# A mixture of experts computed densely, against shared experts dense and routed ones over blocks sorted by expert

### What does this kernel compute?

```python
def _L0_ffn_ref(x, gate_w, gate_b, sw1, sb1, sw2, sb2, rw1, rb1, rw2, rb2):
    B, S, D, F, O = (4, 512, 256, 1024, 256)
    E, NS, K = (4, 2, 2)
    weights = jax.nn.softmax(x @ gate_w + gate_b, axis=-1)
    topk_w, topk_i = jax.lax.top_k(weights, K)
    sh = jax.nn.relu(jnp.einsum('bsd,ndf->bsnf', x, sw1) + sb1)
    shared = (jnp.einsum('bsnf,nfo->bsno', sh, sw2) + sb2).sum(axis=2) / NS
    rh = jax.nn.relu(jnp.einsum('bsd,edf->bsef', x, rw1) + rb1)
    eo = jnp.einsum('bsef,efo->bseo', rh, rw2) + rb2
    gathered = jnp.take_along_axis(eo, topk_i[..., None], axis=2)
    routed = (gathered * topk_w[..., None]).sum(axis=2)
    return shared + routed
...
h = h + _L0_ffn_ref(_layernorm(h, axis=-1), ...)
```

### What was edited?

The first mixture becomes two stages. `shared_experts` keeps the dense form for the two shared experts alone; it also writes the normalised rows to memory, ranks each (token, choice) pair within its expert with two matmuls and a chain on VectorE, writes each pair's token number and probability into a table of 27 x 512 places (96 indirect transfers of 128 entries), and stores `Hs`. A place belongs to one expert's block; 12288 pairs fill 24 to 27 blocks, and empty places carry spare rows. `routed_experts` goes over all 27 blocks: it gathers the rows of 512 places by four indirect transfers, transposes them, runs the same eight steps with that block's expert, whose weights are loaded and split anew for each block, multiplies by the probability and adds the rows to the residual in memory by four indirect adding transfers. Relative attention loads `Hs` from memory again. The new functions are cut here.

```diff
-    def vector(self, dve):
+    def vector(self, dve, loaded=None):
         for t in range(NT):
+            if loaded is not None and t % RELOAD == 0:
+                dve.wait_ge(loaded[t // RELOAD], 16)
             last = dve.bn_stats(self.stats[:, t, :], self.Hs[:, t, :])
...
+def shared_experts(nc, Hs, dram, blocks_to):
...
+            def keep_xn(g):
+                sp.wait_ge(xn_ready, TPG * (g + 1))
+                rows = dram["xn"][g * GT:(g + 1) * GT, :].rearrange("(t p) d -> p t d", p=P)
+                sp.dma_start(rows, slot_of(g)).then_inc(xn_out[g % 2], 16)
...
+            rows = dram["h"][0:NT * P, :].rearrange("(t p) d -> p t d", p=P)
+            stores = [(0, HALF_T)] + [(HALF_T + EBT * i, HALF_T + EBT * (i + 1)) for i in range(BLOCKS)]
+            for n, (t0, t1) in enumerate(stores):
+                sp.wait_ge(out_added, 2 * NE * BLOCKS + 1 if n == 0 else 2 * (NE + NE - 1) * BLOCKS + 2 + 2 * n)
+                sp.dma_start(rows[:, t0:t1, :], Hs[:, t0:t1, :]).then_inc(stored, 16)
+            sp.wait_ge(stored, 16 * len(stores))
...
+            pool.wait_ge(slots_init, 16 * 3)
+            pool.wait_ge(routed, 1)
+            for c in range(2):
+                for t in range(NT):
+                    pool.indirect_dma_start(dram["slots"][:, :],
+                                            bass.IndirectOffsetOnAxis(slot_i[:, c, t:t + 1].bitcast(U32), 0),
+                                            pairs[:, c, t, :], None).then_inc(slots_out, 16)
+            pool.wait_ge(slots_out, 16 * 2 * NT)
...
+            def count_routes():
+                pe.wait_ge(out_added, BEFORE_ROUTES)
+                every = chosen[:, :, :, :].rearrange("p h t c -> p (h t c)")
+                pe.matmul(acc[:, 2, 0:NT * R], tri[:, :], every, start=True, stop=True)
+                pe.matmul(acc[:, 3, 0:NT * R], ones[:, :], every, start=True, stop=True).then_inc(counted, 1)
+                pe.wait_ge(counted_read, 1)
...
+            def routes():
+                done = [0]
+                def step(instruction):
+                    instruction.then_inc(route_chain, 1)
+                    done[0] += 1
+                    dve.wait_ge(route_chain, done[0])
...
+                dve.wait_ge(w_split, 2 * 2 * NE + 1)
+                dve.wait_ge(counted_read, 1)
+                for c in range(R):
+                    last = dve.tensor_tensor_scan(runs[:, :, c], ones[:, 0:NT], count[:, :, c], 0.0, ALU.mult, ALU.add)
+                step(last)
+                step(dve.tensor_tensor(over, runs[:, NT - 1, :].unsqueeze(2).broadcast_to([P, R, FULL]),
...
+                    dve.tensor_copy(pairs[:, c, :, :].bitcast(I32)[:, :, 0], token_id[:, :])
+                    last = dve.reduce_sum(pairs[:, c, :, 1], parts[2 * c + 1], AX.X)
+                step(last)
+                dve.tensor_copy(slot_i, slot).then_inc(routed, 1)
...
+def routed_experts(nc, dram, blocks_to):
...
+        def expert_of(eng, b):
+            return eng.value_load(blocks_to[0:1, b:b + 1], min_val=0, max_val=ROUTED - 1)
...
+        @block.sync
+        def _(sp):
+            def table_rows(b):
+                if b >= 2:
+                    sp.wait_ge(table_in[b % 2], 16 * (b // 2))
+                rows = dram["slots"][b * EB:(b + 1) * EB, :].rearrange("(t p) w -> p t w", p=P)
+                sp.dma_start(table[:, b * EBT:(b + 1) * EBT, :], rows).then_inc(table_in[b % 2], 16)
+            def load(b, part, e):
+                if b >= 1:
+                    sp.wait_ge(w_lo_ready, 2 * (b - 1) + part + 1)
+                src = dram["moe_w"][bass.ds(e + SHARED, 1), :, part * CH:(part + 1) * CH]
+                sp.dma_start(w_raw[:, part, :], src.rearrange("e p c -> p (e c)")).then_inc(raw_in[part], 16)
+            table_rows(0)
+            e = expert_of(sp, 0)
+            load(0, 0, e)
+            load(0, 1, e)
+            sp.dma_start(b1[:, :, :], dram["moe_b1"][:, SHARED:, :]).then_inc(w_in, 16)
+            sp.dma_start(ident[:, :], dram["ident"]).then_inc(w_in, 16)
+            sp.dma_start(b2[:, :, :], dram["moe_b2"][:, SHARED:, :].broadcast_to([P, ROUTED, D])).then_inc(w_in, 16)
+            table_rows(1)
+            for b in range(1, RBLOCKS):
+                if b + 1 < RBLOCKS:
+                    table_rows(b + 1)
+                e = expert_of(sp, b)
+                load(b, 0, e)
+                load(b, 1, e)
...
+        @block.gpsimd
+        def _(pool):
+            def gather(b):
+                pool.wait_ge(table_in[b % 2], 16 * (b // 2 + 1))
+                if b >= 2:
+                    pool.wait_ge(bank_done, place["x", b - 2, 1] + 1)
+                for t in range(EBT):
+                    j = b * EBT + t
+                    pool.indirect_dma_start(xg[:, b % 2, t, :], None, dram["xn"][:, :],
+                                            bass.IndirectOffsetOnAxis(token[:, j, 0:1], 0)).then_inc(gathered[b % 2], 16)
+            def split_low(b, part):
+                cols = slice(part * CH, (part + 1) * CH)
+                pool.wait_ge(w_hi_ready, PARTS_W * (2 * b + part + 1))
+                pool.tensor_tensor(w_lo[:, b % 2, cols], w_raw[:, part, :], w_hi[:, b % 2, cols].bitcast(F32),
+                                   ALU.subtract).then_inc(w_lo_ready, 1)
+            def scatter(b):
+                pool.wait_ge(out_ready, b + 1)
+                if b >= 1:
+                    pool.wait_ge(scattered, 16 * EBT * b)
+                for t in range(EBT):
+                    j = b * EBT + t
+                    pool.indirect_dma_start(dram["h"][:, :], bass.IndirectOffsetOnAxis(token[:, j, 0:1], 0),
+                                            outb[:, b % 2, t, :], None, compute_op=ALU.add).then_inc(scattered, 16)
+            gather(0)
+            split_low(0, 0)
+            gather(1)
+            split_low(0, 1)
+            for b in range(RBLOCKS):
+                if b + 2 < RBLOCKS:
+                    gather(b + 2)
+                if b + 1 < RBLOCKS:
+                    split_low(b + 1, 0)
+                if b >= 1:
+                    scatter(b - 1)
+                if b + 1 < RBLOCKS:
+                    split_low(b + 1, 1)
+            scatter(RBLOCKS - 1)
+            pool.wait_ge(scattered, 16 * EBT * RBLOCKS)
...
+        @block.tensor
+        def _(pe):
+            def turn_x(b, k):
+                free(pe, ("x", b, k))
+                if k == 0:
+                    pe.wait_ge(gathered[b % 2], 16 * EBT * (b // 2 + 1))
+                for t in range(EBT):
+                    last = pe.transpose(bank_of(("x", b, k))[:, t * P:(t + 1) * P], xg[:, b % 2, t, k * P:(k + 1) * P],
+                                        ident[:, :])
+                last.then_inc(bank_done, 1)
+            def first(s):
+                b, f = divmod(s, FT)
+                free(pe, ("h", s))
+                if f == 0:
+                    pe.wait_ge(x_lo, 2 * (b + 1))
+                    pe.wait_ge(w_lo_ready, 2 * b + 1)
+                mm3(pe, bank_of(("h", s)),
+                    [(w_hi[:, b % 2, k * FF + f * P:k * FF + (f + 1) * P],
+                      w_lo[:, b % 2, k * FF + f * P:k * FF + (f + 1) * P]) for k in range(KT)],
+                    [(xT_hi[:, b % 2, k, :], xT_lo[:, b % 2, k, :]) for k in range(KT)]).then_inc(bank_done, 1)
+            def second(s):
+                b, f = divmod(s, FT)
+                pe.wait_ge(h_lo, s + 1)
+                if f == 0:
+                    pe.wait_ge(w_lo_ready, 2 * b + 2)
+                    if b >= 2:
+                        pe.wait_ge(out_read, 2 * (b - 1))
+                rhs = (w_hi[:, b % 2, W2 + f * D:W2 + (f + 1) * D], w_lo[:, b % 2, W2 + f * D:W2 + (f + 1) * D])
+                for t in range(EBT):
+                    last = mm3(pe, acc[:, 2 * (b % 2) + t // 2, (t % 2) * D:(t % 2 + 1) * D],
+                               [(hid_hi[:, s % 4, t * P:(t + 1) * P], hid_lo[:, s % 4, t * P:(t + 1) * P])], [rhs],
+                               start=f == 0 and t % 2 == 0, stop=f == FT - 1, skip=True)
+                last.then_inc(h_used, 1)
+            pe.wait_ge(w_in, W_ALL)
+            turn_x(0, 0)
+            turn_x(0, 1)
+            for s in range(LAG):
+                first(s)
+            for s in range(STEPS):
+                second(s)
+                for _, b, k in turns_at(s):
+                    turn_x(b, k)
+                if s + LAG < STEPS:
+                    first(s + LAG)
...
+        @block.scalar
+        def _(act):
+            def split_high(b, part, i):
+                cols = slice(part * CH + i * PIECE, part * CH + (i + 1) * PIECE)
+                if i == 0:
+                    act.wait_ge(raw_in[part], 16 * (b + 1))
+                    if b >= 2 and part == 1:
+                        act.wait_ge(h_used, FT * (b - 1))
+                act.activation(w_hi[:, b % 2, cols], w_raw[:, part, i * PIECE:(i + 1) * PIECE], ACT.Identity
+                               ).then_inc(w_hi_ready, 1)
```

(259 more changed lines are left out.)

398 lines of the change are left out of this document (added).

### What does the profiler show before the change?

The page is one execution under the profiler, slowest core; times in us unless marked ns, Lnnn a source line. Parts: engine busy times, 40 slices in busy tenths (PEclk is TensorE's granted clock), DMA queues, the critical chain, the costliest instruction groups (busy, mean ns, idle before and its releaser), DMA issues. The chain is left out here.

```text
span 4543.2 us, 83344 instructions
## 1 busy us (share of the span) xinstructions
PE 4040.4 (89%) x30880; PEld 3499.0 (77%) x30880; DVE 2197.9 (48%) x5257; ACT 1999.0 (44%) x3901; POOL 903.4 (20%) x1234
## 2 busy tenths in 40 slices
PE   6888886899979999999899999998799999996989
PEld 5666664899968889888888898887577777775878
DVE  4444544666653443444434434434566656655333
ACT  2343433444434434434453443443455555553454
POOL 0111112333331110111001101100233333333000
PEclk7899987899989999999999999999899999998999
DMA  6677762000010000000000000000588888884000
GB/s 154 143 166 153 148 127 71 0 0 0 0 37 19 19 19 1 19 19 19 8 12 19 19 0 19 10 1 14 152 212 198 199 201 199 198 196 103 1 29 28
DMA packets 275596, 333.01 MB, mean 73 GB/s; under 512 B 27488, under 2 KB 262752, under 8 KB 271712
## 3 DMA queue, kind: packets, MB, share of 16 engines
q1 hardware_dynamic: 275296, 328.88, 30.4%
HBM read 180.53 MB, written 147.32 MB: 72 GB/s over the span
## 5 line engine op out<-in xcount | busy, mean ns | idle before, releaser
L1019 DVE TENSOR_TENSOR moe_hid_lo<-moe_hid,moe_hid_hi 128x512 fp32r<-128x512 f32 x576 | 427.0, 744 | 1030.1 <-ACT moe_hid L902 1030.1
L900 ACT ACTIVATE moe_hid_hi<-moe_banks,moe_b_now 128x512 fp32r<-128x512 f32 x576 | 397.7, 690 | 1007.1 <-PE moe_banks L48 1005.9
L46 PE MATMUL moe_acc<-moe_w_hi,moe_hid_hi 128*128 128x256 f32 x2304 | 656.4, 285 | 93.5 <-DVE moe_hid_lo L1019 93.5
L47 PE MATMUL moe_acc<-moe_w_lo,moe_hid_hi 128*128 128x256 f32 x2304 | 650.2, 282 | 0.0
L48 PE MATMUL moe_acc<-moe_w_hi,moe_hid_lo 128*128 128x256 f32 x2304 | 649.6, 282 | 0.0
L46 PEld LDWEIGHTS moe_acc<-moe_w_hi,moe_hid_hi 128*128 128x128 f32 x2304 | 440.1, 191 | 130.6 <-issue 69.8
L46 PE MATMUL moe_banks<-moe_xT_hi,moe_w_hi 128*128 (+1 forms) x1152 | 459.8, 399 | 9.7 <-issue 8.8
L48 PE MATMUL moe_banks<-moe_xT_hi,moe_w_lo 128*128 (+1 forms) x1152 | 460.1, 399 | 0.0
L47 PE MATMUL moe_banks<-moe_xT_lo,moe_w_hi 128*128 (+1 forms) x1152 | 459.4, 399 | 0.0
L47 PEld LDWEIGHTS moe_acc<-moe_w_lo,moe_hid_hi 128*128 128x128 f32 x2304 | 441.6, 192 | 22.5
L48 PEld LDWEIGHTS moe_acc<-moe_w_hi,moe_hid_lo 128*128 128x128 f32 x2304 | 443.6, 193 | 0.0
(11 more groups left out here) (305 smaller groups left out, 8913.0 us busy)
## 6 DMA issues: line engine op xcount, KB each, us to landing
skew_s<-a_rband SPq DMA_DIRECT2D x64, 768.0 KB, 4.6
a_punsk<-skew_p SPq DMA_DIRECT2D x128, 381.0 KB, 6.1
moe_w_raw<-in_moe_w SPq DMA_DIRECT2D x24, 1024.0 KB, 4.8
a_bias_p<-skew_s SPq DMA_DIRECT2D x256, 96.0 KB, 3.9
skew_p<-a_bias_p SPq DMA_DIRECT2D x256, 96.0 KB, 2.3
stack<-t_q SPq DMA_DIRECT2D x192, 112.0 KB, 2.3
stack<-t_k SPq DMA_DIRECT2D x192, 112.0 KB, 2.3
t_qs<-stack SPq DMA_DIRECT2D x64, 336.0 KB, 5.3
```

Source lines behind the costliest of these rows:

```text
L46: pe.matmul(out, lh, rh, start=start and k == 0, stop=False, skip_group_check=skip)
L47: pe.matmul(out, lh, rl, start=False, stop=False, skip_group_check=skip)
L900: act.activation(hid_hi[:, f % 4, :], banks[:, f % 4, :], func, bias=bias).then_inc(h_act, 1)
L1019: dve.tensor_tensor(hid_lo[:, j % 4, :], hid[:, j % 2, :], hid_hi[:, j % 4, :].bitcast(F32), ALU.subtract).then_inc(h_lo, 1)
```

### How long did it take before?

| | |
|---|---|
| median of 3 runs | 4576.51 us (4575.38 to 4627.45) |
| the profiled execution, own time | 4545.07 us |
| its span | 4543.2 us |
| mean granted TensorE clock | 0.947 of full speed |
| busy over the span: PE, PEld | 4040.4 us (89%), 3499.0 us (77%) |
| busy over the span: DVE, ACT, POOL | 2197.9 us, 1999.0 us, 903.4 us |

### What was expected?

TensorE was taken to bound the kernel where the change acts. From 4576 us, less 1162 for dropped blocks, plus 770 for routed blocks and 100 once-only, came 4284 us, set at 4275 for slight overlap; range 4200 to 4420 us.

### Faster or slower?

New time over old: 0.9605, so faster.

The kernel after takes 4397.47 us (median of 4 runs, 4368.23 to 4416.27) against 4591.8 us of the kernel before (median of its 4 runs, 4575.38 to 4627.45): a ratio of 0.9605, 95% interval 0.9559 to 0.9651. It is faster by 194 us; 4275 us had been forecast, 301 us less than the 4576 us known then, with a range of 4200 to 4420 us.

A forecast was written before the change was run, and what follows sets the result against it.

The forecast's parts named there:

- The work removed: Dense expert loop of the mixture: dropping 48 routed blocks at 24.2 us each saves 1162 us.
- the block's period: Routed stage: each of 27 new blocks takes 28.5 us with bubbles, 770 us in all.
- the loop: GpSimd's order in a routed block, from weighing through four issues and the split to the next second product: 24 to 28 us.
- TensorE's own work: Routed block on TensorE: the same 144 matmuls plus eight fp32 transposes of about 0.3 us each, 26.6 us.
- The issues and the split: GpSimd in a routed block: four issues of 1 to 2 us, an assumption, then a 4.7 us split.
- The 15 us: Routed block: VectorE has weighed the block before about 15 us into the block; only then is its add issued.
- The costs paid once: Around the routed stage: cold start, last weighing and adding, reload, ranking chain, storing and fences, together 100 us.
- the routed stage's start: Cold start of the routed stage: weight load, split, gather and transposes, none overlapped, about 35 us.
- the last add, the reload and the fences: After the routed blocks: last weighing and adding 10 us, reloading 6.3 MB 30 us, storing and fences 10 us.
- The ranking chain: Once-only ranking of the pairs within their experts, 15 us.
- the 96 transfers: Table writes: should hide beneath the shared experts' second half, about 290 us.
- The other side: Routed blocks: an indirect issue over 4.5 us on GpSimd makes a block 46 us, kernel about 4756 us; slower given 0.06.

### Why was the prediction right in direction and its size off?

**The main cause.** The kernel is faster because 72 blocks of 512 rows became 24 shared and 27 routed ones: the dense part of the mixture fell from 1783.1 to 608.5 us, and the routed stage that replaced it took 920.4 us. It is less fast than forecast because a routed block takes 34.1 us, where 28.5 us had been forecast and a dense one takes 24.0 to 24.4 us. The difference of routed blocks between forecast (770 us) and measurement (920.4 us) is 150 us, and it comes from GpSimd's splitting of the next block's weights (the subtraction that gives their low part), in two ways that cover each other: it stands behind four adding transfers in GpSimd's queue, so that TensorE waits 3.5 us for its end, and while it runs it holds VectorE's subtract of two SBUF operands, on which TensorE waits too, so that the gap is 4.0 us. With the split moved ahead of the transfers alone the hold struck elsewhere and the routed stage took 928.6 us; with only the subtract's operand changed, to be read from the PSUM bank that TensorE wrote instead of ScalarE's copy in SBUF (which leaves bias and relu out of the low part), it took 911.4 us, with both 764.0 us.

**The work removed was sized right.** The forecast took 48 blocks at 24.2 us from the count of matmuls in two windows, 1162 us; the dense part became shorter by 1174.6 us. Counting instructions in a window, rather than adding durations of overlapping matmuls, made that good.

**The term that failed was the block's period, 28.5 us forecast.** The forecast had named the loop: weighing (VectorE's multiplication of the block before's rows by their probabilities) at about 15 us into the block, the issue of four adding transfers, the split, then the next block's first second-layer product. It gave the loop 24 to 28 us, about as long as the 26.6 us it gave TensorE's own work, and took 28.5 us for the block. The issues and the split were sized well: 1.87 us per issue against 1 to 2 us assumed, and 5.11 us against 4.7. The 15 us was wrong. It fits a block whose front runs undisturbed; the front took 21.4 us (2483.10 to 2504.54), as it holds two gaps of 1.78 us and one step of 18 matmuls at the halved clock, 5.29 us for what takes 2.81 us at full clock, and 15.4 us without these. So 21.4 + 7.0 of adds to the split's start + 5.1 + 0.6 to TensorE's start makes the 34.1 us seen. By this sum the gap feeds itself: the clock is halved behind it, the slow step delays the weighing, and the weighing delays the next split.

**TensorE's own work was taken too high**, which hid part of the miss. The forecast added 2.4 us of transposes to a dense block of 24.2 us, which already holds idle time. With both causes removed the shortest routed block took 27.45 us, of which 3.54 us are two gaps, which leaves about 23.9 us of work. That the stage then took 764.0 us, near the forecast of 770 us, is therefore partly luck: about 23.9 us of work, 3.0 us of gaps and some 1.4 us more, with the clock at times halved, stand where the forecast had 26.6 us of work and 1.9 us of bubbles.

**What the forecast did not have at all was the hold.** In the kernel after, VectorE's subtract of two SBUF operands lasted up to 9.8 us, and 5.37 us once in a usual block; 28 of 216 took over 0.8 us, each of them beside a split of GpSimd's. With one operand in PSUM none of 216 took more than 694 ns, with the splits running as before. The trace before had the hint: its subtract had a mean of 744 ns while its median was 693 and its longest 4995 ns. The two groups, before and after (min/median/max in ns):

```profile
L1019 DVE TENSOR_TENSOR moe_hid_lo<-moe_hid,moe_hid_hi x576: 678/693/4995, 1386.5 to 3158.2; 128x512 fp32r<-128x512 f32 x192
...
L1954 DVE TENSOR_TENSOR rt_hid_lo<-rt_hid,rt_hid_hi x216: 677/691/9815, 2071.8 to 2985.6; 128x512 fp32r<-128x512 f32 x108
```

Before, the two splits came once per expert and half of the tokens, 24 in all, so that the holds were lost among 576 subtracts; the change made them two per block, 54 in all. The Trainium skill, "SBUF — State Buffer", section "SBUF: two separate sides", says that VectorE and GpSimd share a pair of ports as an exclusive lock for a whole instruction, also for a VectorE operation with two SBUF inputs against a GpSimd operation that reads SBUF. The runs agree: 5.37 us for a held subtract, 0.69 us when one input is in PSUM.

**The two smaller gaps**, of 1.78 us each, come from ScalarE reading the transposed bank one step earlier than TensorE fills it. With that order mended on ScalarE and VectorE the routed stage took 862.1 us instead of 920.4 us. That is less than the 3.6 us per block of the gaps (about 97 us over 27 blocks), as the hold then struck a subtract that it had missed.

**The costs paid once were taken too high**, 100 us forecast, 56 us measured: 22.3 us for the routed stage's start (35 forecast), 17.4 us more between the stage's last product and the next statistics (50 forecast for the last add, the reload and the fences, much of which overlapped: statistics began when the first quarter of the rows had landed), and 16.6 us more ahead of the first expert. Of the last, 14.1 us are one wait that nobody had forecast: ScalarE waited for the store of the first normalised rows, which stood in the sync engine's queue behind a weight load that itself waited (29.6 us for three loads, from 1374.98):

```profile
1374.98 29.63 SPq L1200 DMA_DIRECT2D moe_w_raw<-in_moe_w  x3
1404.66 0.43 SPq L1212 DMA_DIRECT2D xn<-moe_hid  x1
...
1411.56 1.58 ACT L177 ACTIVATE moe_hid<-residual,moe_shift,moe_rstd 128x256 f32<-128x256 f32 x3 [14.13 <-DMA xn<-moe_hid]
```

The ranking chain took 6 us on VectorE (1810.4 to 1816.5; 15 forecast), and the 96 transfers that write the table, 1.08 us each, were hidden as forecast.

The sum of the parts is -1174.6 + 920.4 + 56.3 = -197.9 us, against -292 us in the forecast's first sum (-1162 + 770 + 100). That the measured time still lies inside the range owes something to luck: routed blocks took 150 us more than forecast, but 44 us less went into costs paid once and 13 us more were saved.

**The other side did not come**: with over 4.5 us per indirect issue the forecast let the kernel end slower, at about 4756 us (by the same sum the break-even is near 3.7 us per issue); measured were 1.58 us for an add and 1.04 us for a gather.

What stays open: how much of the 28.3 us per block with both causes removed would go with the bank order mended as well; from the gaps it would be about 3.0 us, which was not tried. Nor was it tried to remove the hold with bias and relu kept in the low part. Why the stages ahead of the mixture vary by up to 50 us between executions at slightly different clocks is not explained.

### What carries over to other kernels?

Where work is made sparse, a block no longer costs what it did in the dense loop: list every instruction that the side engines now run once per block instead of once per expert, place them on the timeline of one block, and time the loop that they close through in-order queues with the delays that it causes itself. When a wait ends within a fraction of a microsecond of two events, the cause that a trace names is one of the two; take away each alone and both together before believing either. On GpSimd, issue what TensorE needs next ahead of transfers that it does not wait for, and keep long GpSimd operations on SBUF away from VectorE operations with two SBUF inputs; here neither gained anything clear alone, and both together 156 us.

### What did the runs show of the hardware?

- An indirect transfer of 128 rows of 1 KB kept GpSimd busy 1.04 us for a gather and 1.58 us for a scatter that adds, with 0.30 us between two issues; one of 128 entries of 8 bytes took 1.08 us, no less than a gather of 1 KB rows.
- GpSimd's subtract of 128x2048 elements (4.5 to 5.1 us) held VectorE's subtract of two SBUF operands until it ended (up to 5.4 us in a usual block); the same VectorE subtract with one operand in PSUM ran in 0.69 us beside it.
- After a gap of 4.0 us TensorE's granted clock was 0.50 for 5.3 us while it was fully busy; after the gaps of 1.78 us in the same block its matmuls kept their 0.28 us. Such gaps are not free of it: in the run with both causes removed, whose usual blocks have none longer than 1.78 us, the clock still fell to one half 20 times, and its mean over the stage was 0.95.
